# Seams of a transformer kernel: first weight splits, placing of maxima and transposes in another order

### Which function is being tuned?

```python
def attn_a(x):                      # 32 heads of 2, mask keeps the top 10% of sim per row
    xn = layernorm(x) * gamma + beta
    h = xn @ W1.T
    pair = relu(relu(h[:, :, None] - h[:, None, :] + b1) @ W2.T + b2)
    sim = (pair @ W3.T)[..., 0] + b3          # diagonal set to 0
    q, k, v = split(xn @ Wqkv.T + bqkv)
    return x + softmax(q @ k.T / sqrt(2) + mask(sim)) @ v @ Wout.T + bout

def attn_b(x):                      # 16 heads of 16, difference of two scores
    q1, k1, q2, k2, v = split(x @ W_attn)
    return 0.2 * (softmax((q1 @ k1.T - lam * (q2 @ k2.T)) / 4) @ v) @ W_proj

def ffn(x):                         # 512 -> 2 x 2048 -> 512
    gate, up = split(x @ w_gate_up.T)
    return (silu(gate) * up) @ w_down.T

x = x + attn_a(layernorm(x)); x = x + ffn(layernorm(x))
x = x + attn_b(layernorm(x)); x = x + ffn(layernorm(x))
```

### What was edited?

The high and low part of the first upper weights of each feed-forward get a room of their own, and their split moves into the attention before (`first_split`). The last place step of attention one follows as soon as the maxima are issued. In attention two the place steps move within the order, and the table for the exponentials is loaded after the last values. The transposes before feed-forward and attention two go tile by tile for the first half of the tiles, then block by block.

```diff
         for step in order:                          # attention one; the same with 1 in attention two
+            if step == ("first_split",):
+                first_split(k, f, 0)
...
     for t in range(NT):
         order += [maxima.pop(0), ("turn", t)]
+    order.append(("first_split",))
...
         order.append(("exp", n, keys, 1))
+        if not maxima and ("place", LAST_TURN, HA) not in order:
+            order.append(("place", LAST_TURN, HA))
         if n % 4 == 3:
             weighted += [("weighted", n // 4, keys, j) for j in range(2)]
-    assert not maxima
-    order.append(("place", LAST_TURN, HA))
+    assert ("place", LAST_TURN, HA) in order
...
+def first_split(k, f, call):
+
+    u, (act, pool) = NI * call, (k.act, k.pool)
+    act.wait_ge(*raw_loaded(f, u))
+    k.nc.scalar.activation(f.first_hi[:, :], raw_of(f, u)[:, 0:WU], ACT.Copy).then_inc(f.up_hi_made, 1)
+    pool.wait_ge(f.up_hi_made, u + 1)
+    k.nc.gpsimd.tensor_tensor(f.first_lo[:, :], raw_of(f, u)[:, 0:WU], f.first_hi[:, :].bitcast(F32),
+                              ALU.subtract).then_inc(f.up_lo_made, 1)
+    pool.wait_ge(f.up_lo_made, u + 1)
...
-    order += [("split_up", first), ("root",)] + [("norm", t) for t in range(tiles)]
+    order += [("root",)] + [("norm", t) for t in range(tiles)]
...
-            for t in range(tiles):
+            early = tiles // 2
+            for t, i in [(t, i) for t in range(early) for i in range(ND)] + \
+                    [(t, i) for i in range(ND) for t in range(early, tiles)]:
                 pe.wait_ge(z_made, t + 1)
-                for i in range(ND):
-                    s = nc.tensor.transpose(ps[:, OUT_BANK + i, t * P:t * P + P], z[:, t, i * P:i * P + P], k.ident[:, :])
-                    if t == tiles - 1:
-                        s.then_inc(z_turned, 1)
+                s = nc.tensor.transpose(ps[:, OUT_BANK + i, t * P:t * P + P], z[:, t, i * P:i * P + P], k.ident[:, :])
+                if t == tiles - 1:
+                    s.then_inc(z_turned, 1)
...
-    order += [("stack_b", UNITS - 1), ("own_rows",)]
+    order += [("stack_b", UNITS - 1), ("own_rows",), ("first_split",)]
     for t in range(NT):
         order.append(("values_b", t))
+        if t == 2:
+            order.append(("place_b", 0))
         order += [("max_b", t // 2, g) for g in range(2 * (t % 2), 2 * (t % 2) + 2)]
-        if t % 2:
-            order.append(("place_b", t // 2))
     for n in range(UNITS):
         for t in range(NT):
             order += [("exp_b", n, t, pair) for pair in range(PAIRED)]
+            if (n, t) == (0, 0):
+                order.append(("place_b", 1))
...
             nc.scalar.activation(v[:, t, :], ps[:, side_bank[step], :], ACT.Copy).then_inc(values_made, 1)
+            if t == NT - 1:
+                load_function(k, ACT.Exp)
```

More of the change, by code:

```diff
@@ L174, in build @@
         for step in order:
+            if step == ("first_split",):
+                first_split(k, f, 1)
             for program in heads_stage:
@@ L1241, in feed_forward_weights @@
     f.loaded = [signal(f"ffn_loaded_{i}") for i in range(RING + MORE)]
+    f.first_hi, f.first_lo = (sb(mem, "ffn_first_" + part, [P, WU], F32R) for part in ("hi", "lo"))
     f.up_hi_made, f.up_lo_made, f.down_hi_made, f.down_lo_made = (
@@ L1319, in feed_forward @@
     rooms, down_rooms = UP_ROOMS[call], DOWN_ROOMS[call]
-    up_hi, up_lo = (k.sb(mem, f"{name}up_{part}", [P, rooms, WU], F32R) for part in ("hi", "lo"))
+    more_hi, more_lo = (k.sb(mem, f"{name}up_{part}", [P, rooms - 1, WU], F32R) for part in ("hi", "lo"))
     down_hi, down_lo = (k.sb(mem, f"{name}down_{part}", [P, down_rooms, WD], F32R) for part in ("hi", "lo"))
@@ L1329, in feed_forward, with up_hi, up_lo @@
     OUT_BANK = 4
+    def up_hi(u):
+        room = (u - first) % rooms
+        return more_hi[:, room - 1, :] if room else f.first_hi[:, :]
+    def up_lo(u):
+        room = (u - first) % rooms
+        return more_lo[:, room - 1, :] if room else f.first_lo[:, :]
     def up_banks(u):
@@ L1349, in tensor @@
                 bank = up_banks(u)[which]
-                for m, (w_part, z_part) in enumerate(((up_hi, z_hi), (up_hi, z_lo), (up_lo, z_hi))):
+                for m, (w_part, z_part) in enumerate(((up_hi(u), z_hi), (up_hi(u), z_lo), (up_lo(u), z_hi))):
                     if m == 2:
@@ L1356, in tensor @@
                         at_w = (2 * i + which) * P
-                        s = nc.tensor.matmul(ps[:, bank, 0:T], w_part[:, (u - first) % rooms, at_w:at_w + P],
-                                             z_part[:, i, :],
+                        s = nc.tensor.matmul(ps[:, bank, 0:T], w_part[:, at_w:at_w + P], z_part[:, i, :],
                                              start=(m, i) == (0, 0), stop=(m, i) == (2, ND - 1))
@@ L1429, in scalar @@
                 act.wait_ge(f.up_done, u - rooms + 1)
-            nc.scalar.activation(up_hi[:, (u - first) % rooms, :], raw_of(f, u)[:, 0:WU],
-                                 ACT.Copy).then_inc(f.up_hi_made, 1)
+            nc.scalar.activation(up_hi(u), raw_of(f, u)[:, 0:WU], ACT.Copy).then_inc(f.up_hi_made, 1)
         elif kind == "split_down":
@@ L1456, in gpsimd @@
             pool.wait_ge(f.up_hi_made, u + 1)
-            room = (u - first) % rooms
-            nc.gpsimd.tensor_tensor(up_lo[:, room, :], raw_of(f, u)[:, 0:WU], up_hi[:, room, :].bitcast(F32),
+            nc.gpsimd.tensor_tensor(up_lo(u), raw_of(f, u)[:, 0:WU], up_hi(u).bitcast(F32),
                                     ALU.subtract).then_inc(f.up_lo_made, 1)
@@ L1637, in tensor @@
         if kind == "turned_b":
-            for t in range(NT):
+            for t, i in [(t, i) for t in range(NO) for i in range(ND)] + \
+                    [(t, i) for i in range(ND) for t in range(NO, NT)]:
                 pe.wait_ge(z_made, t + 1)
[L1641 to L1644, removed]
+                s = nc.tensor.transpose(ps[:, SIDES[i], t * P:t * P + P], z[:, t, i * P:i * P + P], k.ident[:, :])
+                if t == NT - 1:
+                    s.then_inc(z_turned, 1)
         elif kind == "product_b":
```

### What did one profiled run look like?

How to read it: one execution, slowest core, us unless ns; L and a number is a source line. 1 busy time by engine, 2 the same in 40 slices (tenths; PEclk the granted TensorE clock), 3 DMA queues, 4 the chain that set the end, 5 groups by cost and what they waited for, 6 DMA issues and landing times. The chain is left out here.

```text
span 763.6 us, 10952 instructions; the slowest of 8 cores (759.2 to 763.6 us)
## 1 busy us (share of the span) xinstructions
PE 689.0 (90%) x4270; PEld 394.7 (52%) x4270; DVE 475.6 (62%) x899; ACT 426.3 (56%) x686; POOL 151.8 (20%) x103
## 2 busy tenths in 40 slices
PE   2699999999999993899997869999997988968998
PEld 2243343343433332454452348888885544538997
DVE  4768779979988968866661276344345334556333
ACT  1478898888888870466665535333331213645552
POOL 1000000000005009940000024523220300016552
PEclk9799999999999995999999869999999998999999
DMA  4014000000000000000000065332331392018500
GB/s 101 0 39 129 1 1 2 1 1 1 3 1 1 1 1 1 1 1 1 3 1 0 0 214 186 93 114 84 98 109 42 89 267 57 2 54 310 174 2 27
DMA packets 12485, 42.29 MB, mean 55 GB/s; under 512 B 3233, under 2 KB 4273, under 8 KB 11922
## 3 DMA queue, kind: packets, MB, share of 16 engines
q1 hardware_dynamic: 11858, 41.03, 17.3%
q10 hardware_dynamic: 576, 0.56, 0.3%
HBM read 37.05 MB, written 3.67 MB: 53 GB/s over the span
## 5 line engine op out<-in xcount | busy, mean ns | idle before, releaser
L760 DVE TENSOR_SCALAR pair_in<-key_words,row_words 128x512 f32<-128x512 f32 x448 | 184.9, 488 | 20.2 <-PE ps L638 19.3
L848 ACT ACTIVATE pair_mid<-ps,row_bias 128x512 f32<-128x512 f32 x224 | 147.9, 688 | 34.3 <-PE ps L638 29.5
L638 PE MATMUL ps<-pair_in,w_hi 128*64 128x512 f16 x896 | 147.0, 393 | 2.9 <-DVE pair_in L760 2.8
L1458 POOL TENSOR_TENSOR ffn_up_lo<-ffn_raw,ffn_up_hi 128x1024 fp32r<-128x1024 f32 x32 | 77.7, 2428 | 189.7 <-ACT ffn_up_hi L1430 189.7
L1119 DVE TENSOR_REDUCE maxes<-ps 128x2 f32<-128x1024 f32 x64 | 75.3, 1219 | 38.9 <-PE ps L1037 38.7
L638 PEld LDWEIGHTS ps<-pair_in,w_hi 128*64 128x64 f16 x896 | 51.7, 109 | 77.0 <-issue 16.4
L638 PE MATMUL ps<-pair_in,w_lo 128*64 128x512 f16 x448 | 89.1, 391 | 0.0
L1162 ACT ACTIVATE ex<-ps 128x512 f32<-128x512 f32 x112 | 61.5, 595 | 31.2 <-PE ps L1056 30.0
L1409 DVE TENSOR_TENSOR ffn_down_lo<-ffn_raw,ffn_down_hi 128x512 fp32r<-128x512 f32 x32 | 47.3, 1482 | 25.4 <-ACT ffn_down_hi L1436 25.3
L653 PE MATMUL ps<-pair_mid,w_slide 128*32 128x512 f32 x512 | 61.6, 598 | 0.0
L1398 DVE TENSOR_TENSOR ffn_inner<-ffn_silu,ps 128x512 f32<-128x512 f32 (+1 forms) x32 | 17.7, 554 | 62.9 <-PE ps L1357 60.4
(11 more groups left out here) (233 smaller groups left out, 994.2 us busy)
## 6 DMA issues: line engine op xcount, KB each, us to landing
ffn_raw<-in_w_ffn SPq DMA_DIRECT2D x32, 768.0 KB, 5.0
qk_sent<-qk_halves SPq DMA_DIRECT2D x4, 768.0 KB, 7.3
wb_qk<-in_wb_qk SPq DMA_DIRECT2D x1, 2048.0 KB, 13.9
stack<-qk_sent SPq DMA_DIRECT2D x8, 256.0 KB, 8.7
stack<-qk_sent SPq DMA_DIRECT2D x4, 384.0 KB, 7.8
lam_in<-in_lambdas SPq DMA_DIRECT2D x1, 1024.0 KB, 6.1
wb_v<-in_wb_v SPq DMA_DIRECT2D x1, 1024.0 KB, 15.9
wb_proj<-in_wb_proj SPq DMA_DIRECT2D x1, 1024.0 KB, 17.9
```

The lines of the kernel that those rows point to most:

```text
L638: s = nc.tensor.matmul(ps[F2 * half:F2 * half + F2, bank + which, :], w_part[:, :], words.rearrange("p (s two) -> p s two", two=2)[:, :, o ...
L760: s = nc.vector.tensor_scalar(p.pair_in[:, (4 * n + i) % N_PAIR, :], p.key_words[:, :], p.row_words[:, row:row + 1], None, ALU.min)
L848: nc.scalar.activation(p.pair_mid[:, n % NG, which, :], ps[:, bank + which, :], ACT.Relu, bias=bias).then_inc(p.mid_made, 1)
L1458: nc.gpsimd.tensor_tensor(up_lo[:, room, :], raw_of(f, u)[:, 0:WU], up_hi[:, room, :].bitcast(F32), ALU.subtract).then_inc(f.up_lo_made, 1)
```

### How long did it take before?

| what | before |
| --- | --- |
| time, median of 3 | 765.07 us |
| the profiled execution: its own time / its span on the slowest core | 764.88 us / 763.6 us |
| busy share of PE, DVE, ACT, POOL | 90%, 62%, 56%, 20% |
| mean granted clock of TensorE, cores 0 to 7 | 0.946 to 0.953 |
| mean of one reduction of maxima in attention one (L1119), 64 of them | 1219 ns |
| mean of one split of upper weights on GpSimd (L1458) / on ScalarE (L1430) | 2428 ns / 1045 ns |
| load of ScalarE's function table before the first exponential of attention two, on the chain that ended last | 1.28 us |

### What was expected?

TensorE, busy 90% of the span, was taken as the bound, with gains at its waits between stages. 1.5 + 1.8 + 2.0 + 1.4 + 5.5 = 12.2 us, from 765.1 to about 753 us, range 748.5 to 758.5.

### Faster or slower?

Run time went down by 1.3%.

The changed kernel took 755.15 us (median of 754.18, 753.44, 756.13 and 804.18). In some executions a lower granted clock on some cores lengthened whole stages; comparisons leave these out (here 804.18 us, and 860.71 and 780.77 us of before), and four of the six experiments, where it touched nearly every execution, are read by stages, on cores whose stage it spared. So compared, the ratio to the kernel before is 0.9869, 95% interval 0.9851 to 0.9887: of 764.4 us, the mean of 763.73 and 765.07, that is 10.0 us less.

The account below looks back on a forecast made before the run.

Parts of the forecast that it names:

- four sums: Forecast gains: attention one 1.5 us, splits beside the variance 3.8, transposes 1.4, attention two 5.5; together 12.2 us.
- Attention one: End of attention one: last maxima's DMA, 2.6 us, hidden amid exponentials; up to 1.2 us reduction wait remains; gain 1.5 us.
- Splits beside the variance: Variance steps into feed-forward one and two, 2.04 and 2.17 us: splitting earlier leaves 0.2; gains 1.8 and 2.0 us.
- Transposes: Into feed-forward one and attention two: ten transposes instead of thirteen precede the first copy; gain 0.7 us each.
- Attention two: First 2.0 us wait goes, slow clock may return 1.5; second placing and table load give 2.5 to 3; together 5.5 us.
- The strongest way to no gain: Splits beside attention stretch VectorE by 2 us each, placings stall TensorE as long, its clock falls; about 766 us.

### Why was the prediction right or wrong?

The forecast was 753 us, a gain of 12.2 us made of four sums; 755.15 us and 10.0 us were measured. The direction was right; two of the four sums were well off, by 2.4 us too little and 3.5 us too much, so that the total came within 2.2 us is in part luck.

**The main cause of the outcome.** Two moves off the end of a chain made most of the gain. The last maxima of attention one, sent among the exponentials, saved 3.9 us in the changed kernel, and 3.8 us with that move alone. The two variance steps, no longer beside GpSimd's split of the first weights, saved 1.86 and 1.99 us. The gain stayed under the forecast because attention two, meant to bring 5.5 us, brought 2.0 (its three stages from 86.13 to 84.15 us): on the slowest core its first exponentials now wait 5.1 us for the DMA of their maxima, which takes 8.07 us to land and is issued 1.58 us late.

**Attention one: 1.5 us forecast, 3.9 measured.** The mechanism was right and the term too small. The DMA of 2.6 us was hidden and 0.8 us of waiting for the last reduction came in its place, within the 1.2 us that the forecast allowed for it. What the sum left out is TensorE's clock: in the 10 us that hold the gap and the start of the last exponentials the kernel before had granted clocks of 0.66 to 0.83, the changed one 1.00, and from the last exponentials to the addition to x it took another 1.8 us less. For attention two the forecast had priced just that effect.

**Splits beside the variance: 3.8 us forecast, 3.8 measured on the steps.** The steps went from 2.04 and 2.17 to 0.18 us. With the splits put back alone they took 2.02 and 2.15 us again, starting just after GpSimd's split and ending with it, and the first seam grew by 1.8 us. Feed-forward two gained 1.9 us in all.

**Transposes: 1.4 us forecast, about 0.8 measured.** The step that failed: "ten transposes instead of thirteen precede the first copy", taken as 0.7 us at each seam. The copy does start earlier, but TensorE works in order and does all sixteen transposes before the first product. The chain went from 13 transposes (3.02 us), a copy of 0.61 us and two handovers (0.02 and 0.14 us), 3.79 us in all, to 16 transposes in 3.65 us. By first starts, the seam into attention two gained 0.35 us, and the one into feed-forward one was 0.5 us shorter than before even with the splits put back.

**Attention two: 5.5 us forecast, 2.0 measured.** This step failed. TensorE's two waits for the maxima went, and the value products run at a granted clock of 1.00 on the slowest core, as forecast. But the forecast followed only TensorE, VectorE and ScalarE, and put the maxima's DMA at nothing, as if it landed as soon as it was wanted. In the kernel before, its issue and the first exponentials stand so on the slowest core:

```profile
628.40 10.46 SPq L1856 DMA_DIRECT2D stack<-max_t_b  x2
...
637.60 0.72 PE L1698 MATMUL ps<-stack 97*128 97x256 f32 x4
```

The exponentials started late enough to hide it; it was nearly the limit already, since one core there shows a wait of 0.5 us for it. In the new order TensorE is ready for the exponentials 17.8 us after the first value product, where it started them after 22.1 to 24.1 before, but the DMA is issued no earlier: 13.2 us after that product where SyncE is free, against 12.1 to 12.4 before. The DMA engines then work on the stacks of the last units, and the 4 KB take 8.07 us; on half the cores, the slowest among them, SyncE is still issuing those stacks and adds 1.3 to 1.7 us. Three runs bear this out. With the maxima's DMA issued ahead of the last unit's stacks the wait was gone, and the stretch from the values to the exponentials fell from 22.0 to 17.7 us. With it issued at once on ScalarE's own queue it took 7.94 us all the same; the longest wait fell from 5.3 us to 3.4, and the kernel took 753.95 us beside 755.09, which is within the noise. With the order of attention two alone in the kernel before, the wait was there too (3.0 us). So the order is worth 23.1 - 17.7 = 5.4 us up to the first exponentials, and the late DMA takes 4.3 of them back.

**The strongest way to no gain**, splits that stretch VectorE's work inside the attentions and placings that stall TensorE as long as before, did not come about: the attention stages got shorter, not longer. A cost of the split in attention two does not show either: with the order alone and no split two cores took 60.6 and 60.9 us from the first value product to the addition to x, and with the split four of sixteen (two runs of 8 cores) took 60.3 to 61.0. The others took 62.4 to 63.7, and what of that is the late issue and what a lower granted clock was not separated.

### What carries over to other kernels?

When a step is moved forward, follow every link of its chain, the transfer included: a DMA that was hidden can set the new limit as soon as its consumer comes earlier. Here 4 KB took about 8 us among bulk transfers, from either of two queues, and at most 4.45 us when issued ahead of the last of them, so issue a small one before the bulk. A gap on TensorE can cost its own length and a slower clock behind it: removing one of 2.6 us gave 3.8 here. A tiny VectorE instruction on the critical chain can last as long as the GpSimd instruction that runs beside it (2.02 us instead of 0.18 here), so keep bulk work of GpSimd away from such chains.

### What did the runs show of the hardware that was not expected?

The clock at one seam isn't the same on all cores of one execution. In 16 us at the end of attention one two of the eight cores of the changed kernel kept the 2.4 GHz level or nearly (granted clocks 1.00 and 0.95), and six fell toward 1.2 GHz (0.71 to 0.81). The stretch of the first core, which kept it, and of the fourth, which didn't (us, PE busy, granted clock, DMA share, GB/s):

```profile
422.00:438.00 16.00, 10.30 (x56) 1.00 0.09 23
...
422.00:438.00 16.00, 13.22 (x54) 0.74 0.00 1
```

The cores that kept it reached feed-forward one's first product in 11.2 to 11.4 us from the addition to x, the others in 13.4 to 13.5, and before the change all took 15.8. The slowest core sets the time, so those 2.1 us on two cores don't count. The reverse happened in feed-forward two: its first six down products took 2.73 us on the fourth core and 1.61 to 1.63 on the other seven (granted clocks from 676 to 690 us: 0.78 against 0.88 to 1.00), and that core's chain is the one on the page.
